# The state-space stage of a four-layer model kernel, run once for four sequences instead of twice for two

## Chip, cores and metric

One NeuronCore of a Trainium2 chip runs the whole kernel. The metric is the device time of one execution in microseconds (us), the median of several runs. PE is TensorE, DVE is VectorE, ACT is ScalarE, POOL is GpSimd and SP is the engine that issues the DMAs.

## What is computed

Four sequences of 512 tokens with 128 features pass through four layers, each of an attention-like and a feed-forward part, in fp32. The change touches only the first part of the third layer. It takes the input, normalises it (layer norm without weights), and sends each sequence six times through a Mamba block with the same weights, with a residual each time. The block, cut to what matters (ED = 256 channels, N = 16 states, K = 4 taps):

```python
xz = rmsnorm(y) @ W_in                      # 512 x 512: xs and z
xc = silu(causal_conv4(xs) + conv_b)
dt, Bm, Cm = split(xc @ W_x)                # 64, 16, 16 columns
delta = softplus(dt @ W_dt + b_dt)
dA  = exp(delta[..., None] * A)
dBx = delta[..., None] * Bm[:, :, None, :] * xc[..., None]
h = scan(a1*a2, a2*b1 + b2)                 # over the 512 tokens, for each channel and state
y_out = (einsum('blen,bln->ble', h, Cm) + Dp * xc) * silu(z) @ W_out
```

The six rounds of one sequence depend on each other. Different sequences do not.

## The kernel before

Features lie on the 128 partitions and the 512 tokens of a sequence on the free axis, so a sequence is a tile of 128 x 512. An outer loop `Fori(0, 2)` takes two sequences (GROUP = 2) through all stages: `stage_load`, `stage_taylor`, `stage_moe`, `stage_softmax`, `stage_local`, `stage_ln_y`, `stage_mamba`, `stage_lowrank`, `stage_delta`, `stage_moe`, `stage_store`. Each stage is written out by hand: every engine has its own list of instructions, run in order, and the engines meet through semaphores. A stage ends with the clearing of its semaphores and a barrier of all engines. `stage_ln_y` is the layer norm in front of the Mamba rounds (helpers at L62 to L89); x and y of the two sequences stay in SBUF from stage to stage.

`stage_mamba` (from L1367) runs 12 passes (CHAINS = 2 sequences x 6 rounds, the two sequences taking turns), each of 16 units, one for each state. For unit u of a pass:

- PE spreads the row of B for this state over the partitions (`spread_b`, L1491), ACT copies it to SBUF (`copy_b`, L1653), POOL multiplies it with delta*x into m_bx (`state_input`, L1413);
- ACT computes the decays exp(delta*A) into PSUM, one for each half e of the channels (`decay`, L1663). It may begin the one of unit u+1 when the scan of the same half of unit u is through;
- DVE scans both halves (`run_states`, L1750) and multiplies with the spread row of C (`weigh`, L1756);
- PE adds the result into the PSUM banks of y (`reduce`, L1526, four matmul records for two fp32 products).

DEEP = 3 buffers of m_bx, RING = 6 of m_h; B is spread four units ahead.

Beside these units stands the preparation of the next pass q, in a fixed place t (0 to 15) of each engine's list: `mean` (L1446), `root` (L1592, L1594), `normed` (L1741), `conv` in two halves with the reduce of the unit between them (L1455), `conv_out` (L1600), `gate_in` (L1465), `gate_out` (L1606), the two silus (`low_`, `sigmoid_`, `times_`, L1384 to L1398 and L1613, L1621), `dbc` (L1472), `first_part` and `next_part` with `rest` (the split of B and C into three bf16 parts), `dt` (L1488), `dt_out`, `soft_exp`, `soft_log` and `deltas` (L1403, L1405). After the last unit of a pass DVE multiplies with the gate (`gate`, L1765), PE makes the output product at t = 0 of the next pass (`out_product`, L1520) and DVE adds it to y (`finish`, L1770). All preparation and the output product share one PSUM bank, PREP = 7. Six banks hold C (two), the decays (two) and y (two), one holds B.

## Time and profile before

| | us |
|---|---|
| median of 3 runs | 4489.54 (4488.52 to 4498.4) |
| the profiled execution | 4490.48, its span from first to last instruction 4488.7 |
| mean granted clock of PE | 0.930 of full speed |
| busy: PE, DVE, ACT, POOL | 3594.7, 2661.7, 2032.4, 1681.2 |
| first scan of `stage_mamba` to the last instruction of the stage, first turn | 1103.07 to 1960.99 |
| the same, second turn | 3349.14 to 4207.01 |
| DMA traffic | 50.54 MB, 11 GB/s on the mean |

### The profile page before, as it was taken

To read this page: it belongs to the slowest core of one execution; us is meant where nothing else is said; L and a number is where in the kernel's file an instruction comes from. 1 tells how busy PE (TensorE), PEld (TensorE's weight loads), DVE (VectorE), ACT (ScalarE), POOL (GpSimd) and SP (SyncE) were. 2 spreads that over 40 slices of the span, in tenths; PEclk is the share of its full clock that TensorE was granted. 3 is DMA by queue.
4 is the path that set the end of the run, shared out by engine and by line. 5 is a ranking of instruction groups with operands and counts; after the bars stand their busy time and mean duration, and the time that the engine had idled before them with its cause. 6 is when DMAs were issued, how large, how long until landed. Compare 5 with 4: busy or idle time off the path is not lost. (4 is left out here: it accounts for less than half of the span.)

```text
span 4488.7 us, 37317 instructions
## 1 busy us (share of the span) xinstructions
PE 3594.7 (80%) x12324; PEld 1516.1 (34%) x12324; DVE 2661.7 (59%) x3340; ACT 2032.4 (45%) x3560; POOL 1681.2 (37%) x845
## 2 busy tenths in 40 slices
PE   7898987775877778768988989777758777777689
PEld 3433434442222323223334334344422323232233
DVE  4445644442888888864444456434418888888644
ACT  4415532323666665642244145323336665656422
POOL 0003432112767676720000034322127777767200
PEclk9999997886999999998989999978869999999999
DMA  2002000000000000010010020000000000000100
GB/s 58 1 0 66 1 1 9 17 9 0 0 1 0 0 1 1 0 61 0 5 46 1 0 66 1 1 9 17 9 1 0 1 0 0 1 1 0 61 0 5
DMA packets 69319, 50.54 MB, mean 11 GB/s; under 512 B 30997, under 2 KB 61029, under 8 KB 68349
## 3 DMA queue, kind: packets, MB, share of 16 engines
q1 hardware_dynamic: 69116, 48.06, 4.0%
q8 instruction: 100, 1.64, 0.2%
q14 instruction: 103, 0.84, 0.1%
HBM read 39.66 MB, written 1.05 MB: 9 GB/s over the span
## 5 line engine op out<-in xcount | busy, mean ns | idle before, releaser
L1750 DVE TENSOR_TENSOR_SCAN m_h<-ps,m_bx 128x512 f32<-128x512 f32 x768 | 912.8, 1214 | 352.0 <-ACT ps L1663 253.7
L1413 POOL TENSOR_TENSOR m_bx<-m_bb,m_dx 128x1024 f32<-128x1024 f32 x384 | 898.3, 2354 | 304.7 <-ACT m_bb L1653 271.3
L1526 PE MATMUL ps<-m_h,ident 128*128 128x512 f32 x1536 | 755.2, 614 | 276.6 <-DVE m_h L1756 273.6
L536 POOL TENSOR_TENSOR s_p<-s_p,s_ri 128x1024 f32<-128x1024 f32 x128 | 242.2, 1893 | 945.1 <-DVE s_ri L711 945.1
L1663 ACT ACTIVATE ps<-m_dl,mw_a 128x512 f32<-128x512 f32 x768 | 515.1, 686 | 14.7 <-DVE m_h L1750 7.3
L1526 PEld LDWEIGHTS ps<-m_h,ident 128*128 128x128 f32 x1536 | 271.6, 191 | 659.5 <-DVE m_h L1756 414.1
L1756 DVE TENSOR_TENSOR m_h<-m_h,ps 128x1024 f32<-128x1024 f32 x384 | 468.3, 1219 | 10.9
L1653 ACT ACTIVATE m_bb<-ps 128x512 f32<-128x512 f32 x384 | 228.0, 594 | 262.5 <-PE ps L1491 261.9
L1491 PE MATMUL ps<-m_parts,sel 96*128 96x512 bf16 x768 | 245.0, 385 | 21.0 <-ACT m_bb L1653 21.0
L1455 PE MATMUL ps<-m_u,mw_wtap 128*128 128x512 f32 x384 | 195.9, 636 | 49.2 <-DVE m_u L1741 40.1
L456 ACT ACTIVATE fsg<-ps,fba 128x512 f32<-128x512 f32 x128 | 87.9, 687 | 294.3 <-PE ps L427 294.3
L471 DVE SCALAR_TENSOR_TENSOR fsg<-ps,fbb,fsg 128x512 f32<-128x512 f32 x128 | 96.1, 751 | 192.8 <-ACT fsg L456 192.8
L666 ACT ACTIVATE s_p<-ps,s_nm 128x512 f32<-128x512 f32 x256 | 173.0, 683 | 52.2 <-DVE s_nm L705 52.2
L703 DVE TENSOR_REDUCE s_mx<-ps 128x2 f32<-128x1024 f32 x128 | 156.1, 1220 | 60.1 <-PE ps L560 60.1
L845 POOL TENSOR_TENSOR c_p<-c_p,c_ri 128x512 f32<-128x512 f32 x64 | 66.5, 1039 | 332.8 <-DVE c_ri L1265 332.8
L239 PE MATMUL ps<-t_a,t_v 128*128 128x256 f32 (+3 forms) x512 | 176.4, 469 | 1.9 <-DVE t_a L337 1.8
L560 PE MATMUL ps<-s_k,s_q 64*128 64x512 f32 x512 | 144.1, 640 | 16.8 <-issue 15.0
L337 DVE SCALAR_TENSOR_TENSOR t_a<-t_a,t_mask 128x1024 f32<-128x1024 f32 (+3 forms) x128 | 102.4, 823 | 91.1 <-ACT t_a L288 90.3
L674 ACT ACTIVATE s_pt<-ps 128x512 f32<-128x512 f32 x128 | 76.4, 597 | 176.5 <-PE ps L573 176.2
L1491 PEld LDWEIGHTS ps<-m_parts,sel 96*128 96x128 bf16 x768 | 73.4, 98 | 243.8 <-issue 216.1
L1121 ACT ACTIVATE c_p<-ps,c_nb,c_rq 128x128 f32<-128x128 f32 x256 | 96.3, 462 | 112.6 <-DVE c_nb L1257 112.5
L573 PE MATMUL ps<-ident,s_p 128*128 128x128 f32 x1024 | 139.7, 279 | 8.2 <-DVE s_pt L718 6.2
(347 smaller groups left out, 6039.6 us busy)
## 6 DMA issues: line engine op xcount, KB each, us to landing
c_v<-c_v SPq DMA_DIRECT2D x8, 512.0 KB, 4.7
fwa<-in_L_wa SPq DMA_DIRECT2D x16, 256.0 KB
fwb<-in_L_wb SPq DMA_DIRECT2D x16, 256.0 KB
fwc<-in_L_ffn_w SPq DMA_DIRECT2D x16, 256.0 KB
c_v<-c_v SPq DMA_DIRECT2D x8, 384.0 KB, 5.8
ewa<-in_L_ffn_W SPq DMA_DIRECT2D x16, 128.0 KB, 2.6
ewb<-in_L_ffn_W SPq DMA_DIRECT2D x16, 128.0 KB, 2.6
ewc<-in_L_ffn_W SPq DMA_DIRECT2D x16, 128.0 KB, 2.7
```

Source lines behind the costliest of these rows:

```text
L239: mm = pe.matmul(ps[:, 4 + 2 * (pair % 2) + j, P * t:S], v[:, t, pair % (L0H // 2), j:j + 2, :], a[:, i % 3, j, 0:WIDE[t]], start=(t == 0) ...
L536: pool.tensor_tensor(pr[:, n % RING, :, :], pr[:, n % RING, :, :], ri[:, n % RING, :, None].to_broadcast([P, 2, S]), ALU.mult).then_inc(s[ ...
L666: act.activation(pr[:, n % RING, j, :], ps[:, 2 * (n % 2) + j, :], ACT.Exp, bias=nm[:, n % RING, j:j + 1], scale=SCALE, accum_out=rs[:, n ...
L703: dve.tensor_reduce(mx[:, n % RING, :], ps[:, 2 * (n % 2):2 * (n % 2) + 2, :], AX.X, ALU.max).then_inc(s["rowmax"], 1)
L1413: pool.tensor_tensor(m.bx[:, u % DEEP, :, :], m.bb[:, u % DEEP, None, :].to_broadcast([P, ET, S]), m.dx[:, u // NS % GROUP, :, :], ALU.mul ...
L1455: mm = pe.matmul(ps[:, PREP, :], mw.wtap[:, j, P * e:P * (e + 1)], m.u[:, j:j + S], start=(j == 0), stop=(j == TAPS - 1))
L1491: return pe.matmul(ps[:, bank, :], k.sel3[:, row, None].to_broadcast([6 * NS, P]), m.parts[:, u // NS % GROUP, :], start=True, stop=True)
L1526: mm = pe.matmul(ps[:, BANK_Y + e, :], k.ident[:, :], m.hh[:, u % RING, e, :], start=False, stop=(u % NS == NS - 1))
L1653: act.activation(m.bb[:, u % DEEP, :], ps[:, BANK_B, :], ACT.Copy).then_inc(s["b_sb"], 1)
L1663: act.activation(ps[:, BANK_DA + e, :], m.dl[:, u // NS % GROUP, e, :], ACT.Exp, scale=mw.a[:, e, state:state + 1]).then_inc(s["da_sb"], 1)
L1750: dve.tensor_tensor_scan(m.hh[:, u % RING, e, :], ps[:, BANK_DA + e, :], m.bx[:, u % DEEP, e, :], 0.0, ALU.mult, ALU.add).then_inc(s["h_sb ...
L1756: dve.tensor_tensor(m.hh[:, u % RING, :, :], m.hh[:, u % RING, :, :], ps[:, BANK_C + u % 2, None, :].to_broadcast([P, ET, S]), ALU.mult).t ...
```

## The change

- The outer loop is cut in two. The first runs load to `stage_local` and then writes x to a DRAM buffer x_mid; `stage_mamba` follows once, for all four sequences; the second loop runs `stage_lowrank` to `stage_store` and reads y and x of its two sequences from DRAM (y_mid, x_mid) at the start of `stage_lowrank`.
- `stage_mamba` has 24 passes (CHAINS = 4 x 6), the sequences taking turns. Its input comes by four DMAs, its output leaves by four, each after the last `finish` of its sequence. y of the four sequences lies in k.x and k.y.
- `stage_ln_y` is gone; the layer norm of the four sequences stands at the head of the stage (`center`, `spread_out`, `center_square`, `center_root`, `centered`, `scaled`), between the preparation of the first passes.
- Preparation of a pass is spread over two passes. With p the running pass, a = p+2 gets its `conv` (t = 1 and 3), `gate_in` (5, 6), their copies (2, 4, 5, 6) and the sigmoid of x (7, 8, 14; the gate's at 14, 0, 1); b = p+1 gets `times_x` (2), `dbc` (7), `rest`, `next_part`, `dt`, softplus, `low_z` and `deltas`; `square` and `mean`/`root` of p+3 stand at t = 13 and 15, `normed` of p+2 at t = 0. `out_product` and `finish` of pass p-1 move from t = 0 to t = 12. The gate has three buffers (ZRING).
- `spread_b` is now the first thing of a unit on PE, `spread_c` runs two units ahead.
- The first pass takes other banks for its convolutions, gate product and dt, and its floor, product and deltas run on DVE instead of POOL.

The diff, cut to its core (buffer indices `% GROUP` become `% 2` or `% ZRING` throughout):

```diff
--- before.py
+++ after.py
@@ build
+    x_mid, y_mid = [nc.dram_tensor(n, (BATCH, P, S), F32).ap() for n in ("x_mid", "y_mid")]
...
-                stage_local(nc, k, w, local)
-            stage_ln_y(nc, k)
-            with ExitStack() as mmem:
-                m = mamba_tiles(nc, mmem)
-                stage_mamba(nc, k, mw, m)
+                stage_local(nc, k, w, local, g, x_mid)
+
+        with ExitStack() as mmem:
+            m = mamba_tiles(nc, mmem, k)
+            stage_mamba(nc, k, mw, m, x_mid, y_mid)
+
+        with nc.Fori(0, BATCH // GROUP) as g:
...
@@ stage_local, SP
+                sp.wait_ge(s["x_new"], GROUP)
+                sp.dma_start(x_mid[bass.ds(g * GROUP, GROUP), :, :].rearrange("b p s -> p b s"), k.x[:, :, :]).then_inc(s["x_out"], 16)
+                sp.wait_ge(s["x_out"], 16)
@@ stage_lowrank, SP and PE
+                for dst, src, there in ((k.y, y_mid, s["y_in"]), (k.x, x_mid, s["x_in"])):
+                    sp.dma_start(dst[:, :, :], src[bass.ds(g * GROUP, GROUP), :, :].rearrange("b p s -> p b s")).then_inc(there, 16)
+                pe.wait_ge(s["y_in"], 16)
@@ stage_mamba
-    CHAINS = GROUP * DEPTH
+    CHAINS = BATCH * DEPTH
+            @block.sync
+            def _(sp):
+                for c in range(BATCH):
+                    sp.dma_start(m.y(c), x_mid[c, :, :]).then_inc(s["x_in%d" % c], 16)
+                for c in range(BATCH):
+                    sp.wait_ge(s["y_new"], CHAINS - BATCH + c + 1)
+                    sp.dma_start(y_mid[c, :, :], m.y(c)).then_inc(s["y_out"], 16)
+                sp.wait_ge(s["y_out"], 16 * BATCH)
@@ GpSimd, per unit
-                    if t == 1:
-                        times_z(q - 1)
-                    if q < CHAINS:
-                        if t == 5:
-                            low_x(q)
-                        if t == 7:
-                            times_x(q)
-                        if t == 9:
-                            low_z(q)
-                        if t == 14:
-                            deltas(q)
+                    if t == 2 and p + 1 < CHAINS:
+                        times_x(p + 1)
+                    if t == 4:
+                        times_z(p)
+                    if t == 6 and p + 2 < CHAINS:
+                        low_x(p + 2)
+                    if t == 9 and p + 1 < CHAINS:
+                        low_z(p + 1)
+                    if t == 14 and p + 1 < CHAINS:
+                        deltas(p + 1)
@@ PE, per unit (new order)
+                    spread_b(u + AHEAD + 1)
+                    if t == 0:
+                        skip(p)
+                    if a < CHAINS:
+                        if t == 1:
+                            conv(a, 0, 0)
+                        if t == 3:
+                            conv(a, 1, 0)
+                        if t == 5:
+                            gate_in(a, 0)
+                        if t == 6:
+                            gate_in(a, 1)
+                    if b < CHAINS:
+                        if t == 7:
+                            dbc(b)
+                        if t == 9:
+                            rest(b, 1)
+                        if t == 10:
+                            dt(b, 0)
+                        if t == 11:
+                            dt(b, 1)
+                    if t == 12 and p > 0:
+                        out_product(p - 1)
+                    if t == 15 and p + 3 < CHAINS:
+                        mean(p + 3)
+                    spread_c(u + 2)
                     reduce(u)
+                    if a < CHAINS:
+                        if t == 1:
+                            conv(a, 0, 1)
+                        if t == 3:
+                            conv(a, 1, 1)
+                    if t == 8 and b < CHAINS:
+                        rest(b, 0)
@@ ACT, per unit (new order)
                     copy_b(u + AHEAD)
                     decay(u + 1, 0)
...
+                    if t == 14 and a < CHAINS:
+                        sigmoid_x(a, 2)
+                    if b < CHAINS:
+                        if t == 8:
+                            act.wait_ge(s["dbc_ps"], b + 1)
+                            first_part(b)
+                            step_out(b)
+                        if t == 9:
+                            next_part(b, 1)
+                        if t == 12:
+                            soft_exp(b)
                     decay(u + 1, 1)
...
+                    if a < CHAINS:
+                        if t == 2:
+                            conv_out(a, 0)
+                        if t == 4:
+                            conv_out(a, 1)
+                        if t == 5:
+                            gate_out(a, 0)
+                        if t == 6:
+                            gate_out(a, 1)
...
+                    if b < CHAINS:
+                        if t == 9:
+                            next_part(b, 2)
+                        if t == 10:
+                            dt_out(b, 0)
+                        if t == 11:
+                            dt_out(b, 1)
+                        if t == 12:
+                            soft_log(b)
@@ DVE, per unit
                     weigh(u)
+                    if u == 1 or (t == 0 and 0 < p < CHAINS - 2):
+                        normed(p + 2)
                     if u + 1 < UNITS:
                         run_states(u + 1)
-                    if t == 0 and u > 0:
-                        finish(q - 2)
-                    if t == 1 and q < CHAINS:
-                        normed(q)
+                    if t == 12 and p > 0:
+                        finish(p - 1)
                     if t == NS - 1:
-                        gate(q - 1)
+                        gate(p)
```

The head of the stage, on PE (the other engines' heads follow it):

```python
center(0); center(1); spread_out(0); spread_out(1); center(2); center(3)
mean(0); mean(1)
conv(0, 0, 0); conv(0, 0, 1); spread_out(2); conv(0, 1, 0); conv(0, 1, 1); spread_out(3)
gate_in(0, 0); gate_in(0, 1)
conv(1, 0, 0); conv(1, 0, 1); conv(1, 1, 0)
dbc(0); dt(0, 0); dt(0, 1)
rest(0, 0); conv(1, 1, 1); rest(0, 1)
spread_b(0); spread_b(1); spread_b(2); spread_c(0); spread_c(1)
gate_in(1, 0); gate_in(1, 1); mean(2); spread_b(3)
```

## Rows read from the trace of the kernel before

**Rows 1.** The page's first part: busy time of each engine, share of the span, instructions.

```profile
PE 3594.7 (80%) x12324; PEld 1516.1 (34%) x12324; DVE 2661.7 (59%) x3340; ACT 2032.4 (45%) x3560; POOL 1681.2 (37%) x845
```

**Rows 2.** Windows: us, busy (instructions) per engine, PEclk, DMA share, GB/s.

```profile
1103.07:1176.59 73.52, 57.86 (x129) 20.70 (x127) 57.62 (x50) 46.22 (x73) 57.27 (x25) 0.92 0.00 1
1247.98:1319.37 71.39, 56.06 (x137) 21.07 (x137) 59.20 (x52) 44.78 (x72) 52.12 (x23) 1.00 0.00 0
...
1894.00:1960.99 66.99, 44.94 (x108) 16.42 (x108) 59.80 (x54) 27.55 (x45) 34.97 (x15) 1.00 0.00 0
1066.00:1103.07 37.07, 17.60 (x28) 4.87 (x29) 0.00 (x1) 14.94 (x21) 12.17 (x6) 0.61 0.00 0
```

**Rows 3.** Groups of instructions, regular pass: busy us, mean ns, idle before.

```profile
L1413 POOL TENSOR_TENSOR m_bx<-m_bb,m_dx 128x1024 f32<-128x1024 f32 x17 | 39.8, 2360 | 12.3 <-ACT m_bb L1653 10.8 <-DVE m_h L1750 1.6
...
L1756 DVE TENSOR_TENSOR m_h<-m_h,ps 128x1024 f32<-128x1024 f32 x16 | 19.5, 1219 | 0.4
```

**Rows 4.** Timeline of VectorE, the same pass: start, us, [idle before].

```profile
1255.51 0.69 DVE L1770 SCALAR_TENSOR_TENSOR y<-y,ps 128x512 f32<-128x512 f32 x1 [0.64 <-PE ps L1520]
...
1258.75 1.22 DVE L1750 TENSOR_TENSOR_SCAN m_h<-ps,m_bx 128x512 f32<-128x512 f32 x1 [1.43 <-ACT ps L1663]
...
1269.76 2.34 DVE L1750 TENSOR_TENSOR_SCAN m_h<-ps,m_bx 128x512 f32<-128x512 f32 x2 [2.76 <-ACT ps L1663]
...
1275.95 2.46 DVE L1750 TENSOR_TENSOR_SCAN m_h<-ps,m_bx 128x512 f32<-128x512 f32 x2 [2.60 <-ACT ps L1663]
...
1296.89 2.34 DVE L1750 TENSOR_TENSOR_SCAN m_h<-ps,m_bx 128x512 f32<-128x512 f32 x2 [2.49 <-ACT ps L1663]
```

**Rows 5.** Timeline of all engines around step 3 of that pass.

```profile
1264.24 1.88 PE L1526 MATMUL ps<-m_h,ident 128*128 128x512 f32 x4
...
1267.88 0.69 ACT L1600 ACTIVATE m_cv<-ps,mw_cols 128x512 f32<-128x512 f32 x1 [5.42 <-PE ps L1455]
1268.46 0.59 ACT L1653 ACTIVATE m_bb<-ps 128x512 f32<-128x512 f32 x1
...
1268.94 1.30 ACT L1663 ACTIVATE ps<-m_dl,mw_a 128x512 f32<-128x512 f32 x2
```

**Rows 6.** Timeline, end of the local stage to the first scan.

```profile
1036.68 0.69 DVE L1303 TENSOR_TENSOR x<-x,y 128x512 f32<-128x512 f32 x1
...
1042.08 3.75 PE L66 MATMUL ps<-x,mean_mat 128*128 128x512 f32 x4 [6.22 <-PEq L55]
...
1050.13 0.69 DVE L89 TENSOR_TENSOR y<-xc,sq 128x512 f32<-128x512 f32 x1 [0.55 <-ACT sq L80]
...
1053.92 0.63 ACT L1587 ACTIVATE sq<-y 128x512 f32<-128x512 f32 x1
...
1058.86 6.36 PE L1455 MATMUL ps<-m_u,mw_wtap 128*128 128x512 f32 x8 [2.19 <-DVE m_u L1741]
...
1069.74 0.69 ACT L1600 ACTIVATE m_cv<-ps,mw_cols 128x512 f32<-128x512 f32 x1 [3.79 <-PE ps L1455]
...
1079.74 3.70 PE L1472 MATMUL ps<-m_xc,mw_x 128*96 128x512 f32 x4 [6.32 <-POOL m_xc L1388]
...
1086.77 2.04 PE L1488 MATMUL ps<-m_dts,mw_dt 64*128 64x512 f32 x2 [0.77 <-ACT m_parts L1631]
```

**Rows 7.** Timeline, start of the low-rank stage.

```profile
1963.56 1.96 PE L66 MATMUL ps<-y,mean_mat 128*128 128x512 f32 x4 [3.30 <-PEq L55]
```

**Rows 8.** Timeline, from the store of a turn to the next turn's load.

```profile
2241.70 0.41 SPq L2021 DMA_DIRECT2D out<-sq  x1
2250.17 0.41 SPq L156 DMA_DIRECT2D sq<-in_x  x1
```

**Rows 9.** DMA issues: count, KB each, median us to landing.

```profile
c_v<-c_v SPq DMA_DIRECT2D x8, 384.0 KB, 5.8
...
sq<-in_x SPq DMA_DIRECT2D x2, 512.0 KB, 4.3
...
out<-sq SPq DMA_DIRECT2D x2, 512.0 KB, 3.2
```

More of the change, by code:

```diff
@@ L1487, in dt @@
                         pe.wait_ge(s["dt_abs"], q * ET + e)
-                    pe.matmul(ps[:, PREP, :], mw.wdt[:, P * e:P * (e + 1)], m.dts[:, :], start=True, stop=True).then_inc(s["dt_ps"], 1)
+                    pe.matmul(ps[:, dt_bank(q, e), :], mw.wdt[:, P * e:P * (e + 1)], m.dts[:, :], start=True,
+                              stop=True).then_inc(s["dt_ps"], 1)
                 def spread(bank, u, row):
-                    return pe.matmul(ps[:, bank, :], k.sel3[:, row, None].to_broadcast([6 * NS, P]), m.parts[:, u // NS % GROUP, :],
+                    return pe.matmul(ps[:, bank, :], k.sel3[:, row, None].to_broadcast([6 * NS, P]), m.parts[:, u // NS % 2, :],
                                      start=True, stop=True)
@@ L1528, in reduce @@
                     mm.then_inc(s["y_ps"], 1)
-                mean(0)
-                for e in range(ET):
-                    conv(0, e, 0)
-                    conv(0, e, 1)
+                center(0)
+                center(1)
+                spread_out(0)
+                spread_out(1)
+                center(2)
+                center(3)
+                mean(0)
+                mean(1)
+                for part in range(2):
+                    conv(0, 0, part)
+                spread_out(2)
@@ L1534, in _ @@
+                for part in range(2):
+                    conv(0, 1, part)
+                spread_out(3)
                 for e in range(ET):
                     gate_in(0, e)
+                for part in range(2):
+                    conv(1, 0, part)
+                conv(1, 1, 0)
                 dbc(0)
-                rest(0, 0)
-                rest(0, 1)
                 for e in range(ET):
                     dt(0, e)
-                spread_c(0)
-                for u in range(AHEAD + 1):
-                    spread_b(u)
+                rest(0, 0)
@@ L1544, in _ @@
+                conv(1, 1, 1)
+                rest(0, 1)
+                for u in range(AHEAD):
+                    spread_b(u)
+                spread_c(0)
+                spread_c(1)
+                for e in range(ET):
+                    gate_in(1, e)
+                mean(2)
+                spread_b(AHEAD)
                 for u in range(UNITS):
-                    q, t = u // NS + 1, u % NS
+                    p, t = u // NS, u % NS
+                    a, b = p + 2, p + 1
+                    spread_b(u + AHEAD + 1)
@@ L1681, in _ @@
                 soft_log(0)
+                next_part(0, 1)
+                next_part(0, 2)
+                copy_b(0)
                 for e in range(ET):
                     decay(0, e)
-                for u in range(AHEAD):
+                conv_out(1, 1)
+                for u in range(1, AHEAD):
                     copy_b(u)
-                for step in range(3):
-                    sigmoid_z(0, step)
+                square(2)
+                for e in range(ET):
+                    gate_out(1, e)
@@ L1810, in stage_lowrank @@
-def stage_lowrank(nc, k, w, mw, later):
-    with ExitStack() as mem, Stage(nc, LN_SEMS + "wts affine x_mid m1_ps m1_sb m2_ps m2_sb lo_ps lo_sb out_ps x_new") as s:
+def stage_lowrank(nc, k, w, mw, later, g, x_mid, y_mid):
+    with ExitStack() as mem, Stage(nc, LN_SEMS + "y_in x_in wts affine x_mid m1_ps m1_sb m2_ps m2_sb lo_ps lo_sb out_ps x_new") as s:
         sb = lambda n, sh: mem.enter_context(nc.sbuf_tensor(n, sh, F32))
@@ L2133, in build @@
                                  w["L3_ba"], w["L3_bb"], w["L3_ffn_b2"])
-                stage_lowrank(nc, k, w, mw, [mo])
+                stage_lowrank(nc, k, w, mw, [mo], g, x_mid, y_mid)
                 stage_delta(nc, k, w)
```

353 lines of the change are left out of this document (193 added, 160 removed).

## Prediction, made before the changed kernel was run

> **What bounds the kernel now.** I read the engines' shares first. No engine is full: TensorE 80%, VectorE 59%, ScalarE 45%, GpSimd 37% [rows 1], so the bound has to be found stage by stage. The changed stage comes next. A window table over it shows one regular pass of 16 state steps: 71.39 us, of which VectorE works 59.20, TensorE 56.06, GpSimd 52.12 and ScalarE 44.78. The last pass of a stage, which prepares no successor, works VectorE 59.80 in 66.99 [rows 2]. So VectorE is the bound of the pass, and 71.39 - 59.20 = 12.2 us of each pass is a hole in it. The list of VectorE's instructions in that pass shows where: 2.76 us at step 3, 2.60 at step 4, 2.49 at step 9, always ended by ScalarE's L1663 (the decay), and around step 1 0.64 for the out product and 1.43 for a decay behind it [rows 4]. The reader should see that ScalarE, busy for only 44.78 of the 71.39, is late at just these steps. The timeline of all engines around step 3 says why: ScalarE sat 5.42 us until the second half of the convolution was through TensorE, then did that copy, then the B copy, and only then the two decays that VectorE needed [rows 5]. Preparation and its consumer stand in the same step of the two orders, so TensorE's reduce, which itself waits for VectorE, gets between them.
>
> Outside the passes, from the last write of x by the local stage (1037.37) to the first scan (1103.07, where the first window of [rows 2] begins) VectorE does nearly nothing: 65.7 us [rows 2, 6]; this stands twice in the run. The granted clock of TensorE is 0.61 between 1066 and 1103, and 1.00 in the regular pass [rows 2].
>
> **The change, part by part.**
>
> *1. One fill instead of two.* Removed: 2 x 65.7 = 131.4. In its place:
> - leaving the local stage: 1042.08 - 1037.37 = 4.7 [rows 6], now without a following layer norm stage, but behind the store of x_mid;
> - loading the first sequence: 256 KB, no row has it; between 3.2 (512 KB store) and 5.8 (384 KB copy) from issue to landing, nearest 4.3 for the load of 512 KB [rows 9]. I take 3.9 with its issue;
> - layer norm to the first convolution: 1058.86 - 1042.08 = 16.8, of which 3.8 was a change of stage between y at 1050.1 and L1587 at 1053.92; plus 1 because four means and mean(1) now stand in TensorE's queue: 14.0;
> - convolutions: 1069.74 - 1058.86 = 10.9 as before; they need no hand-over now (two banks), but a spread_out stands between them;
> - copy, floor, sigmoid, product: before 1079.74 - 1069.74 = 10.0. The floor and the product move from GpSimd (2360 ns a wide product) to VectorE (1219 ns [rows 3]): 2.3 less; the gate copies leave the path, about 1 (a copy of 0.6 and a hand-over): 6.7. But dbc(0) now stands behind conv(1,...): 12 matmuls, 5 us at full clock and 10 at half: 2.5 more;
> - dbc to first scan: before 1103.07 - 1079.74 = 23.3. Between dbc's end and dt (1086.77 - 1083.44 = 3.3) only one copy of 0.6 stays (2.7 less), dt(0,1) has its own bank (2.1), deltas go to VectorE (2 x 1.1): 16.3.
>
> Sum: 3.9 + 14.0 + 10.9 + 6.7 + 2.5 + 16.3 = 54.3 from stage start to first scan (61.0 before). Bounds 47 and 62, mostly by the clock. The order leaves TensorE fewer holes here. The Trainium skill (TensorE: Matmul & The Clock Gate, What's actually happening) says that throttled is the default and that activity releases it. By that rule alone the eight matmuls of the second half of the convolutions and the four of dbc would take half as long, some 0.4 less each, 5 in all, and the fill would be near 49. The row of before has 0.61 for this stretch, with TensorE busy 17.6 of 37.1, and the regular pass, where TensorE has few holes, 1.00; so the trace agrees with the rule, but not with full speed from the start, and I keep the row's sum.
>
> The stage's first pass took 73.52 [rows 2]. The new one prepares half of pass 1 as well as pass 2, at a clock that is not yet full: 74, between 66 and 85.
>
> *2. The passes.* I followed the new orders by hand over the 16 steps, with T the start of a step's scan, 3.6 us a step (two scans 2.34 [rows 4], product 1.22 [rows 3]), four matmuls 1.72 in a row with 0.2 to hand over (reduce and conv half, eight of them, from 1264.24 to the copy at 1267.88: 3.64, where four alone show 1.88) and 0.25 more after an idle TensorE, a spread half of a matmul (estimate: one record for two), a decay 0.65, a copy 0.6 to 0.7, a GpSimd product 2.36 [rows 3, 5]. What is needed: both decays of step u+1 by T(u+1). What comes out:
> - step 1: conv(a,0) first half before reduce, second half after it: TensorE ends at T2+4.3. Its copy is now at ScalarE's step 2, after the decays, 4.6 to 5.3 = T3+1.7; B copy 2.3, decay 3.0, needed 3.6: hidden by 0.6;
> - steps 3 to 5: TensorE ends step 3 at T4+5.0; conv_out(a,1) till T5+2.3, B copy 2.9, decay 3.5, needed 3.6: hidden by 0.1, the tightest place;
> - gate copies: decays at T6+3.1 and T7+2.7; hidden;
> - dbc one step before its consumer, there by T8+1.2, ScalarE arrives at T8+1.9; rest(b,0) there at T9+2.6, decay(10,1) ends at 3.9, needed 4.8;
> - out product at step 12 instead of 0: done T12+4.0, wanted by finish at T13+2.3. The 2.1 around step 1 go;
> - GpSimd: 52.1 busy of about 61. Its latest point is the first input of the next pass, ready at T15+0.6 and needed 3 us later.
>
> So I expect nearly all of the 12.2 gone. The floor is 59.2. Pairs of scans in well-covered steps still show holes of a few tenths, and the place at 0.1 will cost something: 59.2 + 1.8 = 61.0 a pass; bounds 59.4 and 63.6 (one wait like the 2.6 of step 4 stays).
>
> First scan to last finish: before 1960.99 - 1103.07 = 857.9, twice 1715.8. New: 74 + 22 x 61.0 - 1.5 (two passes without normed) + 64.9 (last pass 66.99 less 2.1) = 1479.4.
>
> *3. Two loops and the way through HBM (added).*
> - store of x_mid, waited for, in both turns of the first loop: issue 0.4 and 3.2 to 5.8 for the landing (store of out, c_v copy [rows 9]); I take 4.7 each; the stage exit of 4.7 follows in both, as before;
> - one loop turn more: from the store of out (2241.70) to the next load (2250.17) are 8.5 [rows 8]; less 3.6 landing and about 1 for leaving the stage: 4.0. First loop's exit and second's entry: no row; 0 to 4 each, I take 1;
> - y_mid: three of four stores lie beside passes, the last is waited for: 3.5;
> - load of y before lowrank's layer norm: 4.5 in each turn (512 KB: 4.3 [rows 9]). The load of x and of the weights behind it is covered by the layer norm that waits for y alone. Finish to lowrank's first matmul, 1963.56 - 1960.99 = 2.6 [rows 2, 7], twice before, now once.
>
> *Sum.* Before: 2 x (65.7 + 857.9 + 2.6) = 1852.4. New: turn 0 of the first loop 4.7 + 4.7 + 4.0 = 13.4; turn 1 to the first scan 4.7 + 4.7 + 1 + 54.3 = 64.7; passes 1479.4; after it 3.5 + 2.6 + 1 + 2 x 4.5 = 16.1. Together 1573.6: 278.8 less. The profiled execution took 4490.5 (span 4488.7 and 1.8 around it), 1 above the median of the runs: 4490.5 - 278.8 = 4211.7, so 4212. Of it 236 lie between first scan and last finish, nearly all as holes of regular passes (22 x 10.4); the one fill less the new trips to HBM gives the rest.
>
> **The rivals.**
> - *One hole stays in each pass.* For: the slack of 0.1 at step 6 stands on hand-overs of 0.25 each; four matmuls that start late push ScalarE again. Against: a late decay there moves VectorE and with it gives the next steps slack. 22 x 2.6 = 57: 4269. Chance 0.20.
> - *The change doesn't do it:* all preparation still goes through one PSUM bank (PREP), in series with reduce, and the waits only move to other steps. Pass 71.4: 22 x 10.4 = 229 more: 4441, still faster by one fill. Against: each hand-over has one step or more between producer and consumer now. 0.07.
> - *Slower:* TensorE's work in a pass is 102 fp32 records at 0.43 and 34 spreads at half of it, 51 us at full clock (137 records, 56.06 busy with their tails [rows 2]), so at half clock it would be the bound with 102. If the denser order or the fill left the clock low, each such pass costs 41 more; 279 / 41 = 7 of 24 passes decide. All at half: over 5100; as a case, 10 passes: 4620. Against: 1.00 in the regular pass, and the new order fills TensorE more. 0.02.
> - *First pass and fill far longer* (TensorE at half clock with two preparations to do): plus 40: 4252. 0.06.
> - The forecast: 0.65, own range 4190 to 4240.
>
> **How the numbers follow.** The low end: passes at 59.6 (-31) alone gives 4181 and a fill at 51 with it 4178; I take 4183, since a floor without any small hole is unlikely. The high end takes in the one hole: 4285. Left out: the serial bank, the low clock, and a bit on each side, under 0.2 together. Within 0.2% (9 us), what a measurement here tells from no change, needs 270 us of waits to come back: 0.01. Slower 0.02, faster 0.97.
>
> **What would show it.** In the profile after: VectorE busy at 59 in 60 to 62 us in a window of one pass; holes before scans ended by decays below 0.5 us each, where before had three of 2.5 to 2.8 in a pass; first scan some 54 us after the last stage's start; clock 1.00 in the passes. Wrong if a pass shows a hole over 2 us at step 4 to 6 (TensorE's second conv half) or at step 9 (rest), or if the holes before TensorE's x_mid and y_mid waits are over 6 us each.

## The result, and the profile after

The changed kernel takes **4120.47 us** (median of 3 runs, 4115.65 to 4126.38) against 4489.54: ratio 0.917, 95% interval 0.915 to 0.920, 369 us less. The forecast was 4212 with a range of 4183 to 4285. The direction was right and the size was not: 91 us more were gained, and the time lies below the range.

The page of the changed kernel, busy time by engine. TensorE has the work of before and 370 us less to do it in; VectorE is at 64% of the span.

```profile
PE 3491.0 (85%) x12292; PEld 1521.2 (37%) x12324; DVE 2634.2 (64%) x3344; ACT 2036.1 (49%) x3557; POOL 1674.7 (41%) x840
```

Windows over the stage: most of the first pass (it ends 0.9 us before the next pass's first scan), then a regular pass (it answers to the second row of [rows 2]). Columns: us, then busy time and count of PE, PEld, DVE, ACT and POOL, then the granted clock (and two columns on DMA).

```profile
2130.76:2196.70 65.94, 58.51 (x136) 22.72 (x136) 55.66 (x49) 49.37 (x78) 55.69 (x24) 0.89 0.00 0
2255.00:2313.30 58.30, 53.45 (x137) 21.69 (x136) 57.82 (x53) 45.13 (x72) 52.27 (x23) 1.00 0.00 1
```

A regular pass is 58.30 us and VectorE works 57.82 of it. The holes of [rows 4] are gone, all of them; what is left is 0.03 us in a unit. VectorE's timeline over the start and the end of such a pass:

```profile
2255.91 2.33 DVE L1881 TENSOR_TENSOR_SCAN m_h<-ps,m_bx 128x512 f32<-128x512 f32 x2
2258.19 1.29 DVE L1896 TENSOR_TENSOR m_yg<-ps,m_zg 128x512 f32<-128x512 f32 x2
2259.40 1.21 DVE L1887 TENSOR_TENSOR m_h<-m_h,ps 128x1024 f32<-128x1024 f32 x1
2260.53 0.74 DVE L1872 SCALAR_TENSOR_TENSOR m_u<-x,mw_vec,ps 128x512 f32<-128x512 f32 x1
2261.18 2.33 DVE L1881 TENSOR_TENSOR_SCAN m_h<-ps,m_bx 128x512 f32<-128x512 f32 x2
2263.55 1.22 DVE L1887 TENSOR_TENSOR m_h<-m_h,ps 128x1024 f32<-128x1024 f32 x1
2264.69 2.33 DVE L1881 TENSOR_TENSOR_SCAN m_h<-ps,m_bx 128x512 f32<-128x512 f32 x2
...
2314.21 2.33 DVE L1881 TENSOR_TENSOR_SCAN m_h<-ps,m_bx 128x512 f32<-128x512 f32 x2
```

Read the starts, not the durations. Scan pair to scan pair is 2264.69 - 2261.18 = 3.51 us, while the two rows in it last 2.33 + 1.22 = 3.55 and leave 0.03 idle between them: the next scan begins at 2264.69, before the product's record ends at 2264.77. A pass is 5.28 (gate and `normed` in it) + 14 x 3.50 + 3.96 (`finish` in it) = 58.3, all of it VectorE's own pitch. No `[idle before]` stands on any of these rows.

The groups of the page say the same from the other side. The scans waited 12.4 us in all, and the decays on ScalarE, which VectorE waited for before, now wait for VectorE (178.2 us in all):

```profile
L1881 DVE TENSOR_TENSOR_SCAN m_h<-ps,m_bx 128x512 f32<-128x512 f32 x768 | 895.5, 1207 | 12.4 <-ACT ps L1747 9.7
L1747 ACT ACTIVATE ps<-m_dl,mw_a 128x512 f32<-128x512 f32 x768 | 520.1, 690 | 178.2 <-DVE m_h L1881 176.2
L1737 ACT ACTIVATE m_bb<-ps 128x512 f32<-128x512 f32 x384 | 225.7, 588 | 1.8 <-PE ps L1532 1.2
```

Timeline around the stage's start: the store of x_mid in turn 0 and the next turn's load, then the store of turn 1, the stage's load, its first layer norm matmul, first convolution and first scan. It answers to [rows 6].

```profile
1040.31 0.43 SPq L823 DMA_DIRECT2D x_mid<-x  x1
1048.55 0.42 SPq L156 DMA_DIRECT2D sq<-in_x  x1
...
2077.96 0.43 SPq L823 DMA_DIRECT2D x_mid<-x  x1
2085.45 1.28 ACT L1750 ACT_TABLE_LOAD   x1 [12.40 <-PEq L55]
...
2085.48 0.84 SPq L1387 DMA_DIRECT2D x<-x_mid  x2
...
2088.38 3.78 PE L1457 MATMUL ps<-x,mean_mat 128*128 128x512 f32 x4 [12.21 <-DMA x<-x_mid]
...
2100.49 3.70 PE L1485 MATMUL ps<-m_u,mw_wtap 128*128 128x512 f32 x8 [1.34 <-DVE m_u L1872]
...
2104.89 3.60 PE L1485 MATMUL ps<-m_u,mw_wtap 128*128 128x512 f32 x8
...
2130.76 2.34 DVE L1881 TENSOR_TENSOR_SCAN m_h<-ps,m_bx 128x512 f32<-128x512 f32 x2 [2.70 <-POOL m_bx L1430]
```

The fill, stage start at 2085.45 to the first scan at 2130.76, is 45.3 us. The convolution's eight matmuls take 3.70 and 3.60 us here, where the same eight took 6.36 in [rows 6].

### The profile page after: what moved, and what is told of

Its sections match the earlier page's. It is cut to its first block and busy times, and to the rows that moved or that the text cites. A ratio compares the mean times of both kernels' runs of the same rounds, so it can differ in the third digit from the quotient of the medians.

```text
span 4118.9 us, 37254 instructions
## 1 busy us (share of the span) xinstructions
PE 3491.0 (85%) x12292; PEld 1521.2 (37%) x12324; DVE 2634.2 (64%) x3344; ACT 2036.1 (49%) x3557; POOL 1674.7 (41%) x840
## 5 line engine op out<-in xcount | busy, mean ns | idle before, releaser
L1881 DVE TENSOR_TENSOR_SCAN m_h<-ps,m_bx 128x512 f32<-128x512 f32 x768 | 895.5, 1207 | 12.4 <-ACT ps L1747 9.7
L1576 PE MATMUL ps<-m_h,ident 128*128 128x512 f32 x1536 | 722.6, 592 | 2.9 <-DVE m_h L1887 2.9
L1747 ACT ACTIVATE ps<-m_dl,mw_a 128x512 f32<-128x512 f32 x768 | 520.1, 690 | 178.2 <-DVE m_h L1881 176.2
L1887 DVE TENSOR_TENSOR m_h<-m_h,ps 128x1024 f32<-128x1024 f32 x384 | 468.5, 1220 | 11.6
L1576 PEld LDWEIGHTS ps<-m_h,ident 128*128 128x128 f32 x1536 | 292.7, 191 | 256.3 <-issue 236.1
L1532 PE MATMUL ps<-m_parts,sel 96*128 96x512 bf16 x768 | 288.3, 385 | 104.9 <-DVE m_h L1887 94.1
L1485 PE MATMUL ps<-m_u,mw_wtap 128*128 128x512 f32 x384 | 180.2, 592 | 2.3 <-DVE m_u L1872 2.3
L1091 ACT ACTIVATE c_fx<-ps 128x512 f32<-128x512 f32 x64 | 38.2, 597 | 229.6 <-DVE c_q L1213 137.2
```

The lines of the kernel that those rows point to most:

```text
L1485: mm = pe.matmul(ps[:, conv_bank(q, e), :], mw.wtap[:, j, P * e:P * (e + 1)], m.u[:, j:j + S], start=(j == 0), stop=(j == TAPS - 1))
L1532: return pe.matmul(ps[:, bank, :], k.sel3[:, row, None].to_broadcast([6 * NS, P]), m.parts[:, u // NS % 2, :], start=True, stop=True)
L1576: mm = pe.matmul(ps[:, BANK_Y + e, :], k.ident[:, :], m.hh[:, u % RING, e, :], start=False, stop=(u % NS == NS - 1))
L1747: act.activation(ps[:, BANK_DA + e, :], m.dl[:, u // NS % 2, e, :], ACT.Exp, scale=mw.a[:, e, state:state + 1]).then_inc(s["da_sb"], 1)
L1881: dve.tensor_tensor_scan(m.hh[:, u % RING, e, :], ps[:, BANK_DA + e, :], m.bx[:, u % DEEP, e, :], 0.0, ALU.mult, ALU.add).then_inc(s["h_sb ...
L1887: dve.tensor_tensor(m.hh[:, u % RING, :, :], m.hh[:, u % RING, :, :], ps[:, BANK_C + u % 2, None, :].to_broadcast([P, ET, S]), ALU.mult).t ...
```

## The experiments

Eleven kernels, in three groups; the kernel before, run beside each group, took 4496.72 (e1 to e4), 4493.2 (e5 to e8) and 4492.93 us. "Pass" is the mean distance from scan to scan over ten regular passes (second to eleventh of the stage), read from VectorE's timeline; "fill" is the distance from the stage's start to the first scan.

| kernel | time, us | ratio (95%) | pass, us | fill, us |
|---|---|---|---|---|
| kernel before | 4489.5 | 1 | 71.7 | |
| changed kernel | 4120.5 | 0.917 (0.915-0.920) | 58.31 | 45.3 |
| e4: merge only | 4448.1 | 0.989 (0.988-0.991) | 71.7 | 64.2 |
| e1: changed, spread_b last | 4394.9 | 0.977 (0.975-0.979) | 69.7 | 45.5 |
| e2: before, spread_b first | 4615.9 | 1.026 (1.024-1.027) | 77.3 | |
| e3: changed, conv_out in the same unit | 4198.5 | 0.935 (0.933-0.937) | 61.8 | 45.4 |
| e8: changed, spread_c one ahead | 4121.9 | 0.917 (0.916-0.919) | 58.25 | 45.7 |
| e5: changed, helpers on GpSimd | 4123.8 | 0.918 (0.917-0.920) | 58.31 | 48.2 |
| e7: changed, start reordered | 4122.3 | 0.918 (0.917-0.920) | 58.31 | 45.9 |
| e10: changed, start with more banks | 4121.3 | 0.918 (0.917-0.919) | 58.31 | 45.3 |
| e6: changed, finish off VectorE | 4116.1 | 0.916 (0.915-0.917) | 57.85 | 45.4 |
| e9: e6 and normed off VectorE | 4118.5 | 0.918 (0.916-0.919) | 57.85 | 45.2 |
| e11: e9 and e10 together | 4113.9 | 0.916 (0.915-0.917) | 57.85 | 45.2 |

Most regular passes of the kernel before and of e4 take 71.39 us; a few take 73.1, which makes their mean 71.7.

### e4: the merge without the new pass

The stage of the changed kernel (two loops, DRAM tiles, four sequences) with the unit order of the kernel before; the four layer norms stand simply ahead. The cut below is told against the changed kernel.

```diff
 (after's loops, stage_local, stage_lowrank, mamba_tiles)
-    p, t = u // NS, u % NS; a, b = p + 2, p + 1
+    q, t = u // NS + 1, u % NS      # before's orders on all four engines
+    for c in range(BATCH): center(c)
+    for c in range(BATCH): spread_out(c)
```

> One stage for all four sequences as in the changed kernel (two outer loops, x and y by way of DRAM, layer norm in it, but simply ahead of the passes), with the passes in the order of the kernel before: one pass ahead, spread_b last, out_product and finish at t = 0, the helpers of the first pass on GpSimd. Theory E (merging saves one fill and nothing inside a pass): turns of the loop 16, fill 66, passes 73.5 + 22 x 71.4 + 67.0 = 1711, after it 15 us, so 1808 us against 1852: time 4445 us (4430 to 4460). The order of the passes is then worth 4445 - 4120 = 325 us, most of the gain. Rival F (with four sequences in the ring, square(q) waits for the finish of the pass four back and no longer of two back, and the holes of steps 0 and 1, 0.64 and 1.43 us, go with it): another 22 x 2 = 45 us, time 4400 us.

Measured 4448.1 against 4496.7 of the kernel before: 49 us less. From the first scan to the last finish it took 1718.5 us, where 1711 was expected; most of the difference is in four passes of 73.1. A window over one regular pass, to be laid beside the second row of [rows 2]:

```profile
2436.87:2508.26 71.39, 56.06 (x137) 21.07 (x137) 59.19 (x52) 44.70 (x72) 52.11 (x23) 1.00 0.00 0
```

It is the same pass to the hundredth. Theory E holds and rival F falls: more sequences in the ring loosened nothing. From here to the changed kernel 325 us are due to the new orders and the new start: from the stage's start to the last scan's end 1775.3 against 1450.7, of which the fill has 18.9, the first pass 6.8, and the other passes the remaining 299.

### e1 and e2: the place of spread_b, each way

```diff
# e1, the changed kernel
-                    spread_b(u + AHEAD + 1)
                     if t == 0:
                         skip(p)
...
                     if t == 8 and b < CHAINS:
                         rest(b, 0)
+                    spread_b(u + AHEAD + 1)
# e2, the kernel before
                     q, t = u // NS + 1, u % NS
+                    spread_b(u + AHEAD + 1)
...
                             rest(q, 1)
-                    spread_b(u + AHEAD + 1)
```

> The changed kernel with one edit: spread_b(u+4) goes back to the end of TensorE's unit, behind spread_c and reduce, where the kernel before had it. Theory A (the order on TensorE made ScalarE's copy_b, and the decays queued behind it, late in about every second unit, which showed as alternating pitches of 3.51 and 3.69 us and 0.13 us of idle time of VectorE per unit in the kernel before): the pass grows from 58.3 by 16 x 0.1 = 1.6 us, a little more in the two units where two conv matmuls stand behind reduce, so by 1.5 to 3 us; 24 passes give +36 to +72 us, time 4156 to 4190 us. Rival B (the small gaps were due to something else, and copy_b has three units of slack): 4120 us, within 8.

> The kernel before with one edit: spread_b(u+4) stands first in TensorE's unit. Theory A: the alternation of 3.51 and 3.69 us goes, the four holes of steps 0, 1, 3, 4 and 9 stay: 71.4 - 1.6 = 69.8 us per pass, time 4490 - 38 = 4452 us (4430 to 4465). Rival B: no change, 4490 within 9. Rival C (the holes of steps 3 and 4 come from the same order too, since spread_b stands behind the second half of a conv there): the pass falls by 1.6 + 2.5 us or more, time below 4400.

Both expectations were wrong. e1 lost 274 us where at most 72 were expected: the pass is 69.7, and one line's place is worth 11.4 us of it (a part of it may be the clock's, see below). e2 did not gain 38, it lost 119. Timeline of e1 at step 2 (from the third scan of a pass to the fourth, counting steps from 0), all engines:

```profile
2497.56 1.88 PE L1485 MATMUL ps<-m_u,mw_wtap 128*128 128x512 f32 x4
...
2499.27 0.60 PE L1532 MATMUL ps<-m_parts,sel 96*128 96x512 bf16 x2
...
2499.69 0.60 ACT L1737 ACTIVATE m_bb<-ps 128x512 f32<-128x512 f32 x1 [2.82 <-PE ps L1532]
...
2500.18 1.29 ACT L1747 ACTIVATE ps<-m_dl,mw_a 128x512 f32<-128x512 f32 x2
...
2501.00 1.22 DVE L1881 TENSOR_TENSOR_SCAN m_h<-ps,m_bx 128x512 f32<-128x512 f32 x1 [2.00 <-ACT ps L1747]
```

The spread stands behind reduce and the convolution's second half; ScalarE waits 2.82 us for it with the B copy, and the decays are queued behind the copy. The B value itself is wanted only three units later. What is late is the decay, by its place in ScalarE's queue. Most steps have some of this: 0.2 to 0.5 us where no matmul of the preparation stands in between, 1.9 to 2.4 in steps 2, 4 and 10, behind a convolution's second half or a `rest`, and in some passes in step 1 or 14 too. The granted clock is not what makes those of steps 2 and 4: in a pass of 69.5 us these two have their holes at a clock of 1.00. In steps 10 and 14 of that pass the clock is 0.71 and 0.69; they hold 4.5 of its 11.2 us, and how much of these is the clock's was not separated.

Timeline of e2 at step 4:

```profile
1532.48 0.69 ACT L1600 ACTIVATE m_cv<-ps,mw_cols 128x512 f32<-128x512 f32 x1 [4.66 <-PE ps L1455]
1533.07 0.59 ACT L1653 ACTIVATE m_bb<-ps 128x512 f32<-128x512 f32 x1
...
1533.71 0.60 PE L1491 MATMUL ps<-m_parts,sel 96*128 96x512 bf16 x2 [1.27 <-ACT m_bb L1653]
...
1534.37 1.22 DVE L1750 TENSOR_TENSOR_SCAN m_h<-ps,m_bx 128x512 f32<-128x512 f32 x1 [3.43 <-ACT ps L1663]
```

At the head of the unit, spread_b(u+4) waits for copy_b(u+3), the first thing of ScalarE's unit. If ScalarE is still waiting for the convolution of the unit before (4.66 us), then TensorE's whole unit, reduce and preparation, waits too (the spread's 1.27). The two engines run one after the other, not side by side. The small holes did go in steps without preparation (3.50 in steps 6 to 8, 14 and 15, where the kernel before has 3.68 to 3.86, as theory A said), and the steps with preparation grew by more.

So the two halves of the change are not two gains to be added. Of a pass, in us:

| | spread_b last | spread_b first |
|---|---|---|
| preparation as in the kernel before | 71.7 (e4) | 77.3 (e2, stage of two sequences) |
| preparation as in the changed kernel | 69.7 (e1) | 58.3 (changed kernel) |

Each alone gives -2.0 or +5.5; both give -13.4. The rows of this table differ in all that the change moved in a pass: copies one unit after their matmuls, preparation over two passes, `finish` at step 12, C two units ahead. Of these e3 and e8 below take two apart.

### e3: one copy back in the unit of its matmuls

```diff
-                        if t == 4:
+                        if t == 3:
                             conv_out(a, 1)
```

> The changed kernel with one edit: conv_out(a, 1) on ScalarE goes from the unit after its matmuls (t = 4) to the same unit (t = 3), where the kernel before had it. Theory D (a hole of VectorE comes from a ScalarE instruction that waits for matmuls of its own unit, with copy_b and the decay queued behind it): one hole per pass comes back, between 0.3 us (the matmuls end 1.9 us after the weigh that releases reduce, copy, copy_b and decay take another 1.9, and the next scan is due 3.5 us after it) and 2.6 us (the hole of step 4 in the kernel before), on 22 passes +7 to +57 us; I take 1.5 us, time 4153 us. Rival: with spread_b first the order has the slack to take it, 4120 us within 8.

4198.5 us, 78 more; the pass is 61.8, and unit 4 takes 7.02, twice 3.51. Timeline at that place:

```profile
2463.41 0.69 ACT L1683 ACTIVATE m_cv<-ps,mw_cols 128x512 f32<-128x512 f32 x1 [5.37 <-PE ps L1485]
2464.00 0.59 ACT L1737 ACTIVATE m_bb<-ps 128x512 f32<-128x512 f32 x1
2464.47 1.30 ACT L1747 ACTIVATE ps<-m_dl,mw_a 128x512 f32<-128x512 f32 x2
...
2465.30 2.34 DVE L1881 TENSOR_TENSOR_SCAN m_h<-ps,m_bx 128x512 f32<-128x512 f32 x2 [3.43 <-ACT ps L1747]
```

These are the rows of [rows 5] again, with 5.37 for 5.42. Theory D holds, with a price of 3.5 us a pass, above the upper bound of 2.6 that I had taken from step 4 of the kernel before (step 3 has 2.76, in a unit of 6.35). TensorE explains the other 0.67: it began this step's reduce at 2459.78, 1.42 us after the product it adds had ended (2458.36), since it had been busy without a break up to there; in step 3 of the kernel before it was 0.75 (1264.24 after 1263.49).

### e8: spread_c

```diff
-                spread_c(1)
...
-                    spread_c(u + 2)
+                    spread_c(u + 1)
```

> The changed kernel with one edit: spread_c runs one unit ahead of its weigh, not two, as in the kernel before. Theory K (the place of spread_b and the distance between a matmul and its reader do all of it; C has slack, since TensorE's unit reaches spread_c about a scan pair before the weigh that reads it): 4120 us within 8. Rival L (spread_c stands behind half a conv in steps 1 and 3 and comes too late there, VectorE waits some 0.5 to 1.5 us in each): 22 x 1 to 3 us, 4142 to 4186 us.

4121.9 us, pass 58.25: theory K. The second unit of lead for C is worth nothing here.

### e5, e7 and e10: the start of the stage

e5 gives the floor, product and deltas of pass 0 back to GpSimd. e7 changes the order of ScalarE's and TensorE's start, and `normed(2)` comes one unit later on VectorE. e10 has nearly that order, but leaves `normed(2)` in its place, brings `root(2)` forward and takes the gate of sequence 1 off the shared bank:

```diff
# e5
+                low_x(0)
                 low_z(0)
+                times_x(0)
+                deltas(0)
# e7, ScalarE (e10: root(2) before the decays of unit 2, and)
                 square(2)
+                decay(1, 0); decay(1, 1); gate_out(1, 0)
+                decay(2, 0); decay(2, 1); gate_out(1, 1); copy_b(AHEAD)
# e10
-    gate_bank = lambda q, e: BANK_B if q == 0 and e == 0 else PREP
+    gate_bank = lambda q, e: BANK_B if q == 0 and e == 0 else BANK_Y + e if q == 1 else PREP
```

> The changed kernel with one edit: the lower bound, the product and the two delta products of pass 0 go back from VectorE to GpSimd, where the kernel before had them. Nothing else runs while they do, so the whole difference of durations should land in the fill: 2.77 - 0.70 for the bound, 3 x (2.36 - 1.22) for the products, together 5.5 us, 4126 us against 4120 (4124 to 4131). Rival (the fill is set by the layer norm of the other sequences and not by this chain): below 2 us, which only the stretch from the stage's start to the first scan in the profile (45.3 us now) can show.

> The changed kernel with its start in another order: ScalarE forms the decays of units 1 and 2 before it goes on with the gate and the root of sequences 1 and 2, TensorE issues spread_b(3) and spread_c(2) between the two gate matmuls, normed(2) comes one unit later. Theory I (the 7.63 us hole behind the first unit is only the order of ScalarE's queue): the second unit starts 7.6 us earlier, and 4 to 8 us of it are still there at the end of the first pass, 4114 us. Rival J (the first pass is bound by its own chain root, normed, conv, dbc, delta of pass 1, which only moves the hole further back): the first pass ends within 1 us of before, 4120 us.

> The changed kernel with another start: the two gate matmuls of sequence 1 go to the two banks of Y, free until the skip product, and no longer share one bank with each other and with the mean of sequence 2; ScalarE forms the decays of units 1 and 2 as the scans free them, and the root of sequence 2 comes before the second gate copy. Theory N (the hole of the first pass is the chain gate, copy, gate, copy, mean, root, normed, conv through one PSUM bank, 2.7 us for each gate; that is why reordering ScalarE alone left it in place): normed(2) comes some 4 us earlier and the first pass, 66.8 us from scan to scan, becomes 60 to 64; I take 62.5, time 4116 us. Rival O (the chain that binds is behind it, in the conv and gate steps of t = 1 to 6 with their own single bank): 66 us or more, 4120 us.

The times are too close to tell apart (4120.5, 4123.8, 4122.3, 4121.3), but the trace does it. From the stage's start to the first scan of pass 1:

| | to the first scan | first pass | together |
|---|---|---|---|
| changed kernel | 45.31 | 66.84 | 112.14 |
| e5, helpers on GpSimd | 48.24 | 62.37 | 110.60 |
| e7, order | 45.86 | 66.55 | 112.41 |
| e10, order and banks | 45.30 | 63.39 | 108.69 |

Moving the helpers to VectorE takes 2.9 us off the fill, not 5.5 (what covered the rest was not followed), and the first pass gives back 4.5: by these traces that part of the change lost 1.5 us. VectorE's rows after the first unit of the changed kernel and of e10:

```profile
2141.95 1.22 DVE L1881 TENSOR_TENSOR_SCAN m_h<-ps,m_bx 128x512 f32<-128x512 f32 x1 [7.59 <-ACT ps L1747]
```

```profile
2133.40 2.34 DVE L1891 TENSOR_TENSOR_SCAN m_h<-ps,m_bx 128x512 f32<-128x512 f32 x2 [1.47 <-POOL m_bx L1430]
...
2144.08 2.34 DVE L1891 TENSOR_TENSOR_SCAN m_h<-ps,m_bx 128x512 f32<-128x512 f32 x2 [2.92 <-ACT ps L1749]
```

In e7 the hole of 7.59 only moved two units back (4.83 there and more around it): rival J. In e10 3.5 us of it went (a first pass of 63.4, where theory N had 60 to 64), and `normed(2)` starts 8.6 us after the first scan for 12.2 in e7. That the banks did it is not shown by itself: `root(2)` and `normed(2)` stand earlier than in e7, and TensorE's matmuls there ran faster (mean(2) 1.02 us for 2.05, the skip product 1.88 for 3.49). The granted clock over the first pass is 0.97, against 0.89 in the changed kernel:

```profile
2128.34:2191.74 63.40, 55.34 (x137) 22.17 (x136) 56.54 (x50) 50.02 (x79) 56.57 (x24) 0.97 0.00 0
```

### e6, e9 and e11: less work on VectorE

```diff
# e6, TensorE and ScalarE in place of VectorE's finish
                     for e in range(ET):
-                        mm = pe.matmul(ps[:, PREP, :], mw.wout[:, e, :], m.yg[:, e, :], start=(e == 0), stop=(e == ET - 1))
+                        pe.matmul(ps[:, PREP, :], mw.wout[:, e, :], m.yg[:, e, :], start=(e == 0), stop=False)
+                    for e in range(2):
+                        mm = pe.matmul(ps[:, PREP, :], k.ident[:, :], m.y(q % BATCH), start=False, stop=(e == 1))
+                    act.activation(m.y(q % BATCH), ps[:, PREP, :], ACT.Copy).then_inc(s["y_new"], 1)     # t == 13
# e9, further: normed as a copy with a scale (ScalarE, t == 13) and a product (GpSimd, t == 0); root's result in SBUF
+                    act.activation(m.u[:, PADT:PADT + S], m.y(q % BATCH), ACT.Copy, scale=mw.vec[:, 0:1])
+                    pool.tensor_tensor(m.u[:, PADT:PADT + S], m.u[:, PADT:PADT + S], k.sq[:, q % 2, :], ALU.mult)
```

> The changed kernel with finish off VectorE: TensorE adds y twice to out_product's bank by two more matmuls with the identity (0.86 us per pass at the rate of the trace), and ScalarE copies the bank to y (0.6 us) one unit later. Theory G (a regular pass of the changed kernel is nothing but VectorE's own instructions back to back, 58.31 us = 5.28 + 14 x 3.50 + 3.96): the unit of 3.96 becomes 3.50, 0.46 us per pass, 23 passes, -11 us: 4109 us. Rival H (TensorE with 53.4 of 58.3 us, or the ring of waits between the engines, holds the pass as well): pass unchanged at 58.3 or longer, 4120 us or more.

> The kernel with finish on ScalarE (pass of 57.85 us) with one more step off VectorE: from sequence 3 of the first layer on, ScalarE writes y times the norm's weight to m_u at t = 13 (0.6 us), leaves the root in SBUF, and GpSimd multiplies the two at t = 0 (about 1.2 us, half of its 2.36 for 128x1024). Theory G (VectorE's pitch is all that holds the pass): 57.85 - 0.66 = 57.2 us, 21 passes, 14 us less than with finish moved alone: 4120 - 10.5 - 13.9 = 4096 us. Rival M (GpSimd, 53.5 of 57.2 us and some 4 us behind after the two delta products of t = 14, brings the product late, and the conv of t = 1 and all behind it on TensorE wait): pass at 57.9 us or more, 4110 us or more.

> The last two edits together. If their gains lie in different places (regular passes; first pass) they add: -24.4 - 4.3 = 4091 us (4086 to 4100), ratio to the kernel before 0.911. If one of them stays without gain, 4096 or 4116 us.

e6: the pass is 57.85, 0.46 less, as expected to the hundredth. TensorE works 55.0 us of it, 1.6 more than in the changed kernel, where I had expected 0.86:

```profile
2439.43:2497.28 57.85, 55.00 (x140) 22.53 (x140) 57.34 (x52) 45.75 (x73) 52.25 (x23) 1.00 0.00 1
```

From stage start to the last scan's end 1440.3 against 1450.7. Theory G holds: work taken off VectorE at step 12 shortens the pass by all that it took. The time, 4116.1, doesn't show it, since its interval overlaps the changed kernel's.

e9: `normed` is gone from unit 0 (4.62 for 5.28), and unit 5 has become 4.17 for 3.50: the pass stays at 57.85. Theory G does not go on, and rival M's place (GpSimd, steps 14 to 1) is not where it stops: GpSimd's product ended at 2432.9, and the convolution that reads it began at 2438.06 without a wait. VectorE's row at the hole, and windows over steps 1 to 5 and 6 to 15 of that pass:

```profile
2453.26 2.34 DVE L1905 TENSOR_TENSOR_SCAN m_h<-ps,m_bx 128x512 f32<-128x512 f32 x2 [0.59 <-ACT ps L1766]
```

```profile
2435.07:2453.26 18.19, 18.19 (x48) 7.95 (x47) 17.43 (x16) 10.46 (x17) 17.45 (x9) 1.00 0.00 1
2453.26:2488.31 35.05, 33.50 (x86) 13.18 (x84) 34.71 (x31) 31.31 (x51) 31.85 (x14) 1.00 0.00 0
```

TensorE is busy for 18.19 of 18.19 us in the steps with the two convolutions. The prediction had called this the tightest place, with a decay hidden by 0.1 us. 0.66 was taken off VectorE in unit 0 and 0.67 came back in unit 5, so there was no slack to speak of. The changed kernel shows it too: in all 21 regular passes the decay for the scan of step 6 ends 0.13 us before that scan begins, the same distance as at the holes of the kernel before, where the scan waited for it; at steps 2, 3 and 5 it is 1.56. VectorE's own work and TensorE's path from the gate to step 6 are equally long there.

e11 has e10's start and both moves off VectorE: 1436.8 us from stage start to the last scan's end, 14.0 less than the changed kernel, 10.5 in the later passes and 3.4 in the first. The gains of e10 and e6 add, that of `normed` is missing. Its 4113.9 us and ratio of 0.916 lie below the changed kernel's, with intervals that overlap. That it is faster is shown by the trace's stretch, not by the timed runs.

## Why the prediction was wrong in size

By its own terms, each against the profile after:

| term | predicted | measured | difference |
|---|---|---|---|
| 22 regular passes | 61.0 each | 58.3 each | -59 |
| first pass, scan to scan | 74 | 66.8 | -7.2 |
| last pass, less what two passes without normed save | 63.4 | 63.2 | -0.2 |
| fill, stage start to first scan | 54.3 | 45.3 | -9.0 |
| turn 0, last write of x to the next load | 13.4 | 8.5 | -4.9 |
| turn 1, last write of x to stage start | 10.4 | 7.8 | -2.6 |
| last finish to lowrank's first matmul | 11.6 | 10.4 | -1.2 |
| turn of the second loop, out store to next load | 8.5, as before | 4.7 | -3.8 |
| all other stages | 0 | | -3 |

**The step that failed** is the size of the regular pass, "the floor is 59.2 ... 59.2 + 1.8 = 61.0". The holes went, as said, and by a mechanism of which the prediction had one half (see below). Both numbers of the sum were too high:
- 59.2 is VectorE's busy time in a pass that has holes, and that is no floor (the sum of busy records overstates it). Behind a wait a scan stands alone with 1.22; two in a row are 2.33, not 2.44, and the product's record overlaps the next scan's by 0.08. Without holes the same instructions are 57.82 busy: 1.4 less. The right floor is the distance between starts in a step without a wait, 3.51, which the kernel before shows in every second unit of its last pass, though in only one of a regular pass. With the units that hold gate, `normed` and `finish` it makes the 5.28 + 14 x 3.50 + 3.96 = 58.3 that were measured.
- 1.8 was put on for small holes, and 0.5 are there. They had been read off units of 3.68 to 3.86 in the kernel before. e1 and e2 show that these came from `spread_b` behind reduce, which the change removes in all steps without preparation.

22 x 2.7 = 59 of the 91. The lower bound of 59.4, and the 59.6 from which the low end was made, were themselves above the result.

**Right:** no hole over 0.04 us in steps 1 to 15; clock 1.00; the tightest place, for which e9 shows less slack than the 0.1 said; the value of the merge (some 42 in the sum, 49 by e4). **Right only by luck:** I credited the distance between matmul and copy with the whole gain and gave the place of `spread_b` no term. e1 shows 11.4 us of the 13.4 hang on it, and e2 that by itself it costs. The orders were followed together, so the sum came out; a forecast for either half would not have.

**Fill and first pass.** Copy to product (2108.5 to 2117.2, dbc) took 8.7 for 9.2, layer norm 12.1 for 14.0, convolution 8.0 for 10.9, dbc to scan 13.5 for 16.3, load 2.9 for 3.9. The sum, 45.3, is below the stated bound of 47. From the convolution on, the clock has a part in it: the granted clock over the fill is 0.88, where the row of before has 0.61 [rows 2], and the convolution's eight matmuls took 3.70 us for 6.36. Where these matmuls stand it is 1.00 in the changed kernel (2099 to 2110) and 0.56 before:

```profile
2085.45:2130.76 45.31, 33.67 (x69) 12.69 (x70) 11.09 (x14) 29.34 (x43) 5.25 (x4) 0.88 0.08 24
```

```profile
1052.00:1066.00 14.00, 8.43 (x10) 2.93 (x11) 0.75 (x1) 3.89 (x5) 0.00 (x0) 0.56 0.00 0
```

The Trainium skill (TensorE: Matmul & The Clock Gate, What's actually happening) has throttled as the default and activity as what releases it. The trace agrees: TensorE is busy 33.7 of these 45.3 us, and 17.6 of 37.1 in the row of before. The sum by that rule was 49, nearer than mine.

**Rivals.** One hole staying (4269), the serial bank (4441), the low clock and the long first pass did not happen. e3 shows what the first would have cost: 3.5 us a pass, 78 in all, for the 57 that the prediction gave it.

The turns of the loops and the ways out of stages (four terms, costed from [rows 6], [rows 8] and [rows 9]) all came out shorter. They were only read in the trace and not tried.

## What to carry to other kernels

A floor for an engine is the distance from start to start where nothing is waited for, not the sum of the busy records of a stretch with holes. Where two in-order queues feed each other, look at both directions of the exchange: a producer put first pays only if its own consumer never waits for the same unit, and each edit alone can cost what the two together gain. A bound that has been reached can be tested by taking a known piece off it: in e6 that paid in full, in e9 it paid nothing, and the hole showed at which step the next engine stands.

## What the runs showed of the hardware

- The stretch from the stage's start to the last scan repeats to within about 0.4 us in parts that an edit doesn't touch (fill 45.2 to 45.5 in five kernels with the same start), while the stage's start itself lies between 2079.4 and 2095.9 us in profiled executions of kernels with the same code ahead of it. A gain of 10 us is sure in the one and lost in the other.
- A 128x1024 fp32 maximum with a constant takes 0.70 us on VectorE and 2.77 on GpSimd; a product of two such tiles 1.22 and 2.36:

```profile
2109.24 0.70 DVE L1856 TENSOR_SCALAR m_sx<-m_cv 128x1024 f32<-128x1024 f32 x1 [2.12 <-ACT m_cv L1683]
...
2111.79 2.77 POOL L1410 TENSOR_SCALAR m_sz<-m_zg 128x1024 f32<-128x1024 f32 x1 [26.23 <-ACT m_zg L1689]
...
2114.85 1.23 DVE L1860 TENSOR_TENSOR m_xc<-m_cv,m_sx 128x1024 f32<-128x1024 f32 x1 [2.33 <-ACT m_sx L1696]
```

- TensorE's branch at the end of an outer loop's turn lasted 3.71 us in the kernel before and 3.66 in the first loop of the changed kernel, but 0.23 in its second loop. From the store of out to the next load there are then 4.7 us for 8.5 [rows 8]. What makes it short was not tried and stays open.
- The granted clock is below 1.00 even in the passes of the two kernels that lost most: 0.95 over a regular pass of e2 and 0.93 over 70 us of e1, against 1.00 in the changed kernel, with TensorE busy 59.2 of 75.4 and 58.8 of 70.0 us, against 53.5 of 58.3. How much of their loss is the clock's was not separated, and their pass lengths vary (75.4 to 79.7 in e2).

```profile
2416.00:2486.00 70.00, 58.81 (x136) 22.59 (x136) 58.50 (x52) 44.35 (x72) 50.88 (x22) 0.93 0.00 0
```

```profile
1505.20:1580.59 75.39, 59.18 (x136) 21.71 (x136) 58.83 (x53) 44.99 (x72) 52.17 (x23) 0.95 0.00 0
```
